# Two attention parts: sums of exponentials and messages from one pass of products

## The chip, the cores and the metric

The kernel runs on one core of one Trainium2 chip, in one launch. The metric is the device time in microseconds. Its four compute engines work through queues of their own, in order, and meet at semaphores: TensorE (PE: matrix products into the eight PSUM banks), VectorE (DVE), ScalarE (ACT) and GpSimd (POOL). SyncE (SP) issues transfers.

## The reference, cut to what matters

`x` is 8 blocks of 128 rows by 512 columns; eight layers follow one another. Two of them are attentions with many small heads, and the change is about these. The first ("part 1" here) has, for each of 8 batches, 16 heads of 8 channels, 512 queries and 128 keys; the second ("part 2") 32 heads of 16 channels.

```
# part 1, for each batch (D=128 channels, H=16 heads of DH=8, N=512 queries, K=128 keys)
scores = einsum('bdhn,bdhk->bhnk', qh, kh) / DH ** 0.5
prob = softmax(scores, axis=-1)
msg = einsum('bhnk,bdhk->bdhn', prob, vh)          # then merge, concatenate, MLP with batch norm, residual
# part 2, for each 128 rows (32 heads of 16, 8 key/value heads)
probs = softmax(einsum('bhqd,bhkd->bhqk', q, k) * 16 ** -0.5, axis=-1)
out = einsum('bhqk,bhkd->bhqd', probs, v)          # then Wo, residual
```

## The kernel before

Part 1 is `channel_attention` (line 204 on), part 2 is in `after_ffn` (line 1325 on); the FFN of layer 0 lies between them. The order on every engine is written out by hand.

**A slot of part 1.** The 128 channels are laid out as four groups g of 32 partitions, each with four heads h of 8 channels (16 products a batch, j = 4h + g). For batch b, TensorE computes score products as queries by keys (`pe_scores`, L332), and VectorE takes their maxima over the keys (`dve_max`, L485). The maxima are split into two bf16 parts (L489, L491), turned by four small products (`pe_max_turn`, L341) and copied by ScalarE into rows 96 to 127 of the query tile Q (`act_max_rows`, L438). Then come the turned products, keys by queries, less the maximum (`pe_turned`, L353), and their exponentials (`act_exp`, L434) into the tile PT. In slot b the turned products 0 to 15 of batch b and, four steps later, the score products of batch b + 1 alternate, in 20 steps j. A turned product waits for the exponential two before it, a score product for the maximum two before it.

**Sums and messages.** Once the four exponentials of a head number h are there, `pe_denominators` multiplies them by a block of ones, 32 rows of output for each of the four groups, into bank DEN, and `pe_messages` by the values VE, into bank PV. Both accumulate over h, so each row of DEN holds the sum that belongs to the same row of PV. In VE, only the 8 columns of head h are filled for this h; the other 24 are zero. After the fourth head `dve_normalise` takes the reciprocal of DEN in two halves of 256 columns (L499) and multiplies PV by it (L504).

**The tail.** The messages of batch b - 1 go through the MLP in slot b: x products (`pe_mlp_x`, L382) at steps 0 and 9, message products (`pe_mlp_message`, L389) at steps 5 and 10, `act_relu` after exponentials 6 and 11, output products (`pe_mlp_out`, L394) at steps 16 and 17, `dve_add` (L508) among the last maxima. Slot 0 has no tail; slot 7 has no next scores and shares its time with the turning of the FFN's input (L882); the tail of batch 7 follows it. Queries of batch b + 2 are made at step 2 (L291, L408, L467).

**GpSimd in a slot.** It masks keys (`pool_keys`, L531), copies values into VE (L538; this waits for the last message group of the slot before), and subtracts two tensors of 128x3072 for the FFN's weights (`side.pool`, L109), in this order, once a slot.

**A step of part 2** is one of `for b in range(NB + 3)`: it holds 8 turned products of block b (L1589), score products of b + 1 (L1566), queries (L1553), and products of two other layers: expert LoRA (C, of b - 1) and the last attention and the dequantised layer (D, E, of b - 2 and b - 3). `pe_values` makes the sums (L1602) and messages (L1607) of two head numbers, `dve_invert` and `dve_message` are as in part 1 (L1952, L1960), `pe_merge` (L1614) multiplies by Wo.

Of the kernel before, what the change touches and what calls it, by code (L numbers as in the profile page):

```python
# [26 lines left out]
P = 128  # L27
# [170 lines left out]
def channel_attention(nc, s, t):  # L198
# [14 lines left out]
    PV, DEN, A, X = 4, 5, 6, 7  # L213
# [9 lines left out]
    s_ready, s_taken, hi_done, max_split, max_turned, max_rows, t_ready, exp_done, den_done, pv_done, rden_done, msg_done = (  # L223
        sem("l0_" + n) for n in ("s_ready", "s_taken", "hi_done", "max_split", "max_turned", "max_rows", "t_ready", "exp_done",
                                 "den_done", "pv_done", "rden_done", "msg_done"))
# [5 lines left out]
    const_loads = [(s.ident, t["ident"]), (s.neg[96:128], t["neg4"]), (s.ones_blk[4], t["ones4"])]  # L231
    late_loads = [(s.wm0, t["wm0"]), (s.w1m0, t["w1m0"]), (s.w1x0, t["w1x0"]), (s.w2_0, t["w2_0"]), (s.ones_blk[2], t["ones2"]), (s.mask2, t["mask2"])]
# [122 lines left out]
    def pe_denominators(pe, b, p, h):  # L355
        pe.wait_ge(exp_done, b * J + 4 * h + 4)
        if h == 0:
            pe.wait_ge(msg_done, 2 * b)
            if not symbolic(b) and b == 0:
                pe.wait_ge(const_in, CONST)  # L360
# [5 lines left out]
    def pe_messages(pe, b, p, h):  # L366
        if h == 0:
            pe.wait_ge(ve_ready, b + 1)
        for g in range(4):
            last = nc.tensor.matmul(ps[32 * g:32 * g + 32, PV, :], VE[:, p, g, h, :], s.PT[:, (4 * h + g) % DEPTH, :], start=(h == 0), stop=(h == HL - 1))  # L370
        last.then_inc(pv_done, 1)
# [121 lines left out]
    def dve_normalise(dve, b):  # L493

        for half in range(2):
            part = slice(256 * half, 256 * half + 256)
            if half == 0:
                dve.wait_ge(den_done, (b + 1) * HL)
            nc.vector.reciprocal(s.rden[:, part], ps[:, DEN, part]).then_inc(rden_done, 1)  # L499
            dve.wait_ge(rden_done, 2 * b + half + 1)  # L500
            if half == 0:
                dve.wait_ge(pv_done, (b + 1) * HL)
                dve.wait_ge(h_ready, 2 * b)
            nc.vector.tensor_tensor(s.msg[:, part], ps[:, PV, part], s.rden[:, part], ALU.mult).then_inc(msg_done, 1)  # L504
# [38 lines left out]
    with nc.Block() as block:  # L543
# [33 lines left out]
        def _(pool):  # L577
# [4 lines left out]
            pool.wait_ge(s.ones_ready, CONSTANTS)  # L582
            pool_rstd(pool, 0, 1)
# [20 lines left out]
        def _(pe):  # L604
# [36 lines left out]
            def mlp(b):  # L641
                for h in range(2):
                    pe_mlp_x(pe, b, h)
                for h in range(2):
                    pe_mlp_message(pe, b, h)
# [3 lines left out]
            def slot(b, p):  # L649
                tail, ahead, next_scores = has_before(b, 1), has_after(b, 2), has_after(b, 1)  # L650
                for j in range(J + LAG):
# [36 lines left out]
                pe_denominators(pe, b, p, 2)  # L688
# [3 lines left out]
                pe_denominators(pe, b, p, 3)  # L692
                if not has_after(b, 1):
                    ffn.pe_turn(pe, 5)
                pe_messages(pe, b, p, 3)
# [6 lines left out]
        def _(act):  # L702
# [24 lines left out]
            def slot(b, p):  # L727
                for j in range(J):
                    act_exp(act, b, j)
                    if not has_before(b, 1):  # L730
# [13 lines left out]
                    elif j == 6 and has_before(b, 1):  # L744
# [6 lines left out]
            for b in range(NB):  # L751
                slot(b, b % 2)
            ffn.act_take(act, 5)
# [5 lines left out]
        def _(dve):  # L759
# [22 lines left out]
            def last_slot(b, p):  # L782
                fe.late_before_write(dve, b)
                fe.late_after_write(b, p)
                for k in range(5):
                    ffn.dve_normalise(dve, k)
                    if k:
# [11 lines left out]
            def slot(b, p):  # L799
# [6 lines left out]
                if not has_after(b, 1):  # L806
                    last_slot(b, p)
                    return
                for j in range(J):
                    if has_after(b, 1):  # L810
                        dve_max(dve, b + 1, j)
                    if has_after(b, 2) and j == 1:
# [16 lines left out]
            dve_normalise(dve, NB - 1)  # L829
            ffn.dve_normalise(dve, 6)  # L830
            ffn.dve_split(dve, 6)
# [347 lines left out]
def build(nc, t, out):  # L1179
    s = Shared()  # L1180
    with ExitStack() as top:
# [17 lines left out]
        s.ones_blk = {4: sb("ones4", [P, 4, 32])[:], 2: sb("ones2", [P, 2, 32])[:]}  # L1199
# [27 lines left out]
        with ExitStack() as phase:  # L1227
# [9 lines left out]
            s.rden, s.msg = sb("rden0", [P, 512]), sb("msg0", [P, 512])  # L1237
# [70 lines left out]
        with ExitStack() as phase:  # L1308
# [10 lines left out]
            s.rden, s.msg = s.xn[:, 0, :], s.xn[:, 1, :]  # L1319
# [5 lines left out]
def after_ffn(nc, s, t, out):  # L1325
# [6 lines left out]
    S_BANK, T_BANK, XT, PV, DEN, SMALL, Y = 0, 2, 3, 4, 5, 6, 7  # L1332
    order = [("L", 0)]
# [38 lines left out]
    s_ready, s_taken, max_split, max_turned, max_rows, t_ready, exp_done, den_done, pv_done, rden_done, msg_done = (  # L1372
# [1174 lines left out]
```

## Time and profile before

| | |
|---|---|
| median of 3 runs | 893.54 us (888.63 to 894.55) |
| the profiled execution | 900.17 us, its span 898.4 us |
| mean granted TensorE clock | 0.979 |
| TensorE busy | 829.1 us, 92% |
| VectorE busy | 584.9 us, 65% |
| ScalarE busy | 339.6 us, 38% |
| GpSimd busy | 236.8 us, 26% |

The span is from the first to the last instruction. Part 1 lies between about 36 and 252 us, part 2 between about 644 and 898 us. A record is one instruction. An fp32 product is two records of L382's kind; products with rounded fp32 inputs (L332, L353) are one. Matrix products are pipelined, so one starts before the one ahead of it has ended, and the distance between starts is what a product costs.

### The profile page before, as it was taken

Reading aid. Unit: us, or ns where it says so; the run is one execution under the profiler, and the core shown is the slowest. Engines: PE = TensorE matmul, PEld = TensorE weight load, DVE = VectorE, ACT = ScalarE, POOL = GpSimd, SP = SyncE. Lnnn points to the kernel's source line nnn. Section 1 sums busy time; section 2 is a strip of 40 time slices with the busy share of each in tenths; the row PEclk is TensorE's granted clock in tenths of the full one; section 3 lists DMA queues with packets and bytes.
Section 4 is the critical chain, followed back from the end, with each engine's and each line's share of the span. In section 5 each row is a group of like instructions: output and inputs, shape, how many; then the busy total and the mean of one; then the engine's idle time right before and its main releaser. Section 6 shows DMA issues by size and latency. Waiting matters only on the chain. (4 is left out here: it accounts for less than half of the span.)

```text
span 898.4 us, 11629 instructions
## 1 busy us (share of the span) xinstructions
PE 829.1 (92%) x3990; PEld 531.7 (59%) x3990; DVE 584.9 (65%) x1013; ACT 339.6 (38%) x578; POOL 236.8 (26%) x297
## 2 busy tenths in 40 slices
PE   7889999997989999998999898998888999999997
PEld 6634444443367778787888445875655665465444
DVE  3767777667548888884555723687557676766552
ACT  1546666665432222223332233431333333333410
POOL 3445554552012222211221002112212323231221
PEclk8989999998999999999999999999999999999999
DMA  8774444512022222223321670002331011110000
GB/s 209 255 232 162 170 167 167 176 36 94 1 69 79 93 93 94 93 74 120 136 93 47 241 281 1 1 1 51 88 122 36 19 30 48 47 27 22 12 12 24
DMA packets 34167, 83.64 MB, mean 93 GB/s; under 512 B 7170, under 2 KB 13188, under 8 KB 31012
## 3 DMA queue, kind: packets, MB, share of 16 engines
q1 hardware_dynamic: 31216, 79.34, 27.1%
q10 hardware_dynamic: 2900, 3.66, 1.4%
q8 instruction: 28, 0.46, 0.2%
q14 instruction: 23, 0.19, 0.1%
HBM read 65.54 MB, written 2.10 MB: 75 GB/s over the span
## 5 line engine op out<-in xcount | busy, mean ns | idle before, releaser
L485 DVE TENSOR_REDUCE mx<-ps 128x4 f32<-128x512 f32 x128 | 84.3, 686 | 41.2 <-PE ps L332 40.4
L865 POOL TENSOR_TENSOR RW<-RW,RB 128x1024 f32<-128x1024 f32 (+1 forms) x28 | 53.9, 1926 | 177.4 <-DMA RB<-in_base 177.4
L434 ACT ACTIVATE PT<-ps 128x512 f32<-128x512 f32 x128 | 73.6, 597 | 55.7 <-PE ps L353 55.2
L919 ACT ACTIVATE WH<-RB 128x1024 fp32r<-128x1024 f32 (+1 forms) x28 | 23.7, 848 | 146.7 <-DVE RB L929 107.0
L1771 ACT ACTIVATE PT<-ps 128x512 f32<-128x512 f32 x64 | 38.2, 596 | 99.3 <-PE ps L1589 99.2
L353 PE MATMUL ps<-Q,KB 128*128 128x512 f32 x128 | 67.0, 542 | 4.2 <-ACT Q L438 2.3
L332 PE MATMUL ps<-KB,Q 96*128 96x512 f32 x128 | 57.3, 464 | 11.5 <-DVE mx L485 7.0
L957 PE MATMUL ps<-XH,WH 128*128 128x512 f32 x208 | 65.3, 395 | 2.4 <-DVE WLO L932 2.0
L957 PE MATMUL ps<-XLO,WH 128*128 128x512 f32 x208 | 64.2, 390 | 0.0
L957 PE MATMUL ps<-XH,WLO 128*128 128x512 f32 x208 | 64.0, 389 | 0.0
L932 DVE TENSOR_TENSOR WLO<-RB,WH 128x1024 fp32r<-128x1024 f32 (+1 forms) x28 | 32.4, 1159 | 46.9 <-ACT WH L919 46.9
L2023 POOL TENSOR_TENSOR be_var<-be_mv,eps 128x1 f32<-128x1 f32 x40 | 7.9, 197 | 209.0 <-DVE be_mv L1919 208.9
L353 PEld LDWEIGHTS ps<-Q,KB 128*128 128x128 f32 x128 | 24.6, 194 | 52.7 <-ACT PT L434 32.7
L1940 DVE TENSOR_REDUCE mx<-ps 128x4 f32<-128x512 f32 x64 | 41.7, 683 | 13.1 <-PE ps L1566 10.0
L989 PE MATMUL ps<-WH,HH 128*128 128x512 f32 x112 | 45.1, 403 | 2.6 <-DVE HLO L979 2.6
L109 POOL TENSOR_TENSOR SW<-SW,SB 128x3072 f32<-128x3072 f32 x7 | 47.4, 6766 | 0.0
L531 POOL TENSOR_TENSOR KB<-KP,mask 96x512 fp32r<-96x512 f32 x32 | 32.3, 1038 | 53.7 <-PE ps L353 46.2
L957 PEld LDWEIGHTS ps<-XH,WH 128*128 128x128 f32 x208 | 38.2, 188 | 13.9 <-DVE WLO L932 4.1
L929 DVE SCALAR_TENSOR_TENSOR RB<-SG,coeff,RB 128x512 f32<-128x512 bf16 x42 | 43.1, 1053 | 2.7 <-ACT SG L910 2.7
L989 PE MATMUL ps<-WLO,HH 128*128 128x512 f32 x112 | 44.8, 400 | 0.0
L989 PE MATMUL ps<-WH,HLO 128*128 128x512 f32 x112 | 44.8, 400 | 0.0
L957 PEld LDWEIGHTS ps<-XLO,WH 128*128 128x128 f32 x208 | 39.0, 188 | 8.3
(321 smaller groups left out, 1802.0 us busy)
## 6 DMA issues: line engine op xcount, KB each, us to landing
SW<-in_w SPq DMA_DIRECT2D x7, 1536.0 KB, 6.7
SB<-in_base SPq DMA_DIRECT2D x7, 1536.0 KB, 9.9
Q<-QH SPq DMA_DIRECT2D x120, 64.0 KB, 2.0
RW<-in_w SPq DMA_DIRECT2D x14, 512.0 KB, 3.8
RB<-in_base SPq DMA_DIRECT2D x14, 512.0 KB, 4.6
Q<-QL SPq DMA_DIRECT2D x60, 64.0 KB, 2.0
RW<-in_w SPq DMA_DIRECT2D x14, 256.0 KB, 3.0
RB<-in_base SPq DMA_DIRECT2D x14, 256.0 KB, 3.3
```

The source lines that it names most:

```text
L109: nc.gpsimd.tensor_tensor(s.SW[:, p, :, :, :], s.SW[:, p, :, :, :], s.SB[:, p, :, :, :], ALU.subtract).then_inc(diff_done, 1)
L332: nc.tensor.matmul(ps[:, j % 2, :], Q[0:96, p, g, q * P:(q + 1) * P], KB[0:96, p, g, :], start=True, stop=True).then_inc(s_ready, 1)
L353: nc.tensor.matmul(ps[:, 2 + j % 2, :], KB[:, p, g, h * P:(h + 1) * P], Q[:, p, g, :], start=True, stop=True).then_inc(t_ready, 1)
L434: nc.scalar.activation(s.PT[:, j % DEPTH, :], ps[:, 2 + j % 2, :], ACT.Exp, scale=SCALE).then_inc(exp_done, 1)
L485: nc.vector.tensor_reduce(s.mx[:, q, g, 0:HL], ps[:, j % 2, :].rearrange("p (h k) -> p h k", h=HL), AX.X, ALU.max).then_inc(s_taken, 1)
L865: self.nc.gpsimd.tensor_tensor(part(s.RW, first, p), part(s.RW, first, p), part(s.RB, first, p), ALU.subtract).then_inc(self.diff_done, 1)
L929: last = v.scalar_tensor_tensor(s.RB[:, p, m, :], s.SG[:, p, m, :], s.coeff[:, first + m:first + m + 1], s.RB[:, p, m, :], ALU.mult, ALU.add)
L932: v.tensor_tensor(part(s.WLO, first, p), part(s.RB, first, p), part(s.WH, first, p).bitcast(F32), ALU.subtract).then_inc(self.wlo_done, 1)
L957: last = self.nc.tensor.matmul(self.s.ps[:, 4 * p + 2 * m + h, :], w[:, p, m, c * P:(c + 1) * P], x[:, c, 4 * h:4 * h + 4, :].rearrange("p ...
L989: last = self.nc.tensor.matmul(self.s.ps[:, q, :], tokens(h), w[:, p, 0, :], start=(not has_before(j, 1) and k == 0), stop=(not has_after( ...
L1771: nc.scalar.activation(s.PT[:, j, :], ps[:, T_BANK, :], ACT.Exp, scale=16 ** -0.5).then_inc(exp_done, 1)
L1940: nc.vector.tensor_reduce(s.mx[:, q:q + 2, g, :], ps[:, S_BANK + j % 2, :].rearrange("p (q h k) -> p q h k", q=2, h=2), AX.X, ALU.max).the ...
```

## The change

The products with ones go. The values tile VE, which had zeros beside the 8 (part 2: 16) columns of a head, now holds ones in the columns of the head that is two numbers away (`h ^ 2`; part 2: the other of two), so that one product gives 8 rows of messages and 8 rows of sums. Heads 0 and 1 accumulate in one bank, heads 2 and 3 in a second (`PV = (4, 5)`). In each bank half of each 32 rows are messages and the other half sums, and which half is which differs between the banks. The halves are then sorted: ScalarE scales the second bank by a column that is 1 in the low rows and 0 in the high ones (into `dens`) and by its complement (into `num`), and VectorE adds the first bank, scaled the other way, to each. `pe_pick` multiplies `dens` by a selecting matrix, which turns the sums to queries on partitions and leaves one column for each head (64 columns, part 2: 32). VectorE inverts these and repeats each 8 (16) times in `rrep`; `pe_spread` turns this back; VectorE multiplies it by `num`. A few steps move in the queues. Below stand, of part 1, the functions of TensorE, ScalarE and VectorE, then the new fills in GpSimd's start, and then the slots of TensorE, ScalarE and VectorE.

```diff
-    def pe_denominators(pe, b, p, h):
+    def pe_messages(pe, b, p, h):
         pe.wait_ge(exp_done, b * J + 4 * h + 4)
         if h == 0:
+            pe.wait_ge(ve_ready, b + 1)
             pe.wait_ge(msg_done, 2 * b)
...
+        elif h == 2:
+            pe.wait_ge(halves_done, 2 * b)
         for g in range(4):
-            last = nc.tensor.matmul(ps[32 * g:32 * g + 32, DEN, :], s.ones_blk[HL][:, h, :], s.PT[:, (4 * h + g) % DEPTH, :], start=(h == 0), stop=(h == HL - 1))
-        last.then_inc(den_done, 1)
...
+            last = nc.tensor.matmul(ps[32 * g:32 * g + 32, PV[h // 2], :], VE[:, p, g, h, :], s.PT[:, (4 * h + g) % DEPTH, :], start=(h % 2 == 0), stop=(h % 2 == 1))
         last.then_inc(pv_done, 1)
+
+    def pe_pick(pe, b):
+        pe.wait_ge(swapped_done, b + 1)
+        pe.wait_ge(halves_done, 2 * b + 2)
+        for c in range(4):
+            last = nc.tensor.matmul(ps[:, PV[1], 16 * c:16 * c + 16], s.dens[:, c * P:(c + 1) * P], s.pick[:, 0:16], start=True, stop=True)
+        last.then_inc(picked_done, 1)
+
+    def pe_spread(pe, b):
+        pe.wait_ge(rden_done, b + 1)
+        pe.wait_ge(num_done, b + 1)
+        for c in range(4):
+            last = nc.tensor.matmul(ps[:, PV[0], c * P:(c + 1) * P], s.rrep[:, c * P:(c + 1) * P], s.ident, start=True, stop=True)
+        last.then_inc(spread_done, 1)
...
+    def act_halves(act, b):
+        act.wait_ge(pv_done, (b + 1) * HL)
+        act.wait_ge(const_in, CONST)
+        act.wait_ge(picked_done, b)
+        nc.scalar.activation(s.dens[:, :], ps[:, PV[1], :], ACT.Identity, scale=s.low_rows).then_inc(halves_done, 1)
+        act.wait_ge(msg_done, 2 * b)
+        nc.scalar.activation(s.num[:, :], ps[:, PV[1], :], ACT.Identity, scale=s.high_rows).then_inc(halves_done, 1)
...
     def dve_normalise(dve, b):
...
+        dve.wait_ge(halves_done, 2 * b + 1)
+        nc.vector.scalar_tensor_tensor(s.dens[:, :], ps[:, PV[0], :], s.high_rows, s.dens[:, :], ALU.mult, ALU.add).then_inc(swapped_done, 1)
+        dve.wait_ge(halves_done, 2 * b + 2)
+        nc.vector.scalar_tensor_tensor(s.num[:, :], ps[:, PV[0], :], s.low_rows, s.num[:, :], ALU.mult, ALU.add).then_inc(num_done, 1)
+
+    def dve_invert(dve, b):
+        dve.wait_ge(picked_done, b + 1)
+        nc.vector.reciprocal(s.rden[:, :], ps[:, PV[1], 0:64]).then_inc(inverted, 1)
+        dve.wait_ge(inverted, b + 1)
+        dve.wait_ge(spread_done, b)
+        nc.vector.tensor_copy(s.rrep[:, :].rearrange("p (n d) -> p n d", d=8), s.rden[:, :].unsqueeze(2).broadcast_to([P, 64, 8])).then_inc(rden_done, 1)
+
+    def dve_message(dve, b):
+        dve.wait_ge(spread_done, b + 1)
+        dve.wait_ge(num_done, b + 1)
+        dve.wait_ge(h_ready, 2 * b)
         for half in range(2):
...
+            nc.vector.tensor_tensor(s.msg[:, part], ps[:, PV[0], part], s.num[:, part], ALU.mult).then_inc(msg_done, 1)
...
+            for h in range(HL):
+                at = 8 * (h ^ 2)
+                nc.gpsimd.memset(s.VE[:, :, :, h, at:at + 8], 1.0).then_inc(ve_ones, 1)
...
-                    if j == 0 and tail:
-                        pe_mlp_x(pe, b - 1, 0)
-                    elif j == 2 and ahead:
+                    if j == 2 and ahead:
                         pe_queries(pe, b + 2, p)
+                    elif j == 3 and tail:
+                        pe_pick(pe, b - 1)
                     elif j == 5 and tail:
+                        pe_spread(pe, b - 1)
+                    elif j == 7 and tail:
                         pe_mlp_message(pe, b - 1, 0)
-                    elif j == 7:
-                        pe_denominators(pe, b, p, 0)
...
-                    elif j == 11:
-                        pe_denominators(pe, b, p, 1)
-                    elif j == 13:
+                    elif j == 12:
                         pe_messages(pe, b, p, 1)
...
-                pe_denominators(pe, b, p, 2)
                 pe_messages(pe, b, p, 2)
                 if next_scores:
                     pe_max_turn(pe, b + 1)
-                pe_denominators(pe, b, p, 3)
...
+                pe_messages(pe, b, p, 3)
+                if next_scores:
+                    pe_mlp_x(pe, b, 0)
...
                 for j in range(J):
                     act_exp(act, b, j)
+                    if j == 0 and has_before(b, 1):
+                        act_halves(act, b - 1)
...
-                    elif j == 6 and has_before(b, 1):
+                    elif j == 8 and has_before(b, 1):
                         act_relu(act, b - 1, 0)
...
+                if has_before(b, 1):
+                    dve_invert(dve, b - 1)
                 for j in range(J):
                     if has_after(b, 1):
                         dve_max(dve, b + 1, j)
+                    if j == 0 and has_before(b, 1):
+                        dve_message(dve, b - 1)
```

`dve_normalise` stays ahead of the statistics (L158), so VectorE's order in a slot is: the two combinations, the statistics, the reciprocal and the copy, maximum 0, the two multiplies, maximum 1, and so on. In slot 7, which has no maxima, the reciprocal and the copy stand behind the second of the FFN's normalised blocks and the multiplies behind the third. Behind slot 7 the same functions run once more, pick ahead of the two x products and spread behind them. The constants `ones4` and `ones2` are no longer loaded; `pick`, 128x26, is.

Part 2 has the same functions with 32 columns repeated 16 times. There a step's TensorE order is: turned product 0, a turning (A), the dequantised product, **pick**, turned product 1, a turning (D), **spread**, turned product 2, the attention product of D, the merge, turned product 3 (before, the merge stood ahead of the attention product). ScalarE's two scaled copies follow exponential 0, and VectorE's combinations open the step.

## Rows read from the trace of the kernel before

**Rows 1.** The page, part 1: busy us, share of the span, instructions of each engine.
```profile
PE 829.1 (92%) x3990; PEld 531.7 (59%) x3990; DVE 584.9 (65%) x1013; ACT 339.6 (38%) x578; POOL 236.8 (26%) x297
```
**Rows 2.** Windows: us; busy us (instructions) of PE, PEld, DVE, ACT, POOL; PEclk; DMA; GB/s.
```profile
139.86:164.12 24.26, 23.15 (x119) 10.70 (x119) 17.54 (x28) 16.04 (x26) 12.44 (x13) 1.00 0.47 161
719.34:748.67 29.33, 28.31 (x158) 17.18 (x155) 20.47 (x43) 10.58 (x22) 8.16 (x17) 1.00 0.14 37
...
290.67:292.67 2.00, 0.00 (x1) 0.00 (x0) 1.28 (x2) 2.00 (x3) 0.00 (x0) 1.00 0.01 4
415.31:417.88 2.57, 0.01 (x2) 0.03 (x1) 2.46 (x3) 0.63 (x1) 0.00 (x0) 0.94 0.01 3
417.60:421.00 3.40, 3.12 (x7) 2.48 (x8) 2.45 (x4) 2.10 (x3) 0.00 (x0) 0.50 0.36 42
```
**Rows 3.** Lines, TensorE: line, out<-in, shapes, records | busy us, mean ns | idle before.
```profile
L363 PE MATMUL ps<-PT,ones 128*32 128x512 f32 x256 | 36.9, 629 | 0.0
...
L382 PE MATMUL ps<-XN,w1x 128*128 128x512 f32 x32 | 16.3, 595 | 0.0
```
**Rows 4.** Timeline, TensorE, mid-slot: start, us, operation, records [idle before <-releaser].
```profile
145.59 0.40 PE L332 MATMUL ps<-KB,Q 96*128 96x512 f32 x1
145.92 1.06 PE L363 MATMUL ps<-PT,ones 128*32 128x512 f32 x8
146.92 0.50 PE L353 MATMUL ps<-Q,KB 128*128 128x512 f32 x1
```
**Rows 5.** Timeline, all engines, the end of a slot.
```profile
137.23 0.23 DVE L491 TENSOR_TENSOR m<-mx,m 128x64 bf16<-128x64 f32 x1
...
137.94 1.87 ACT L438 ACTIVATE Q<-ps 32x2048 fp32r<-32x2048 f32 x1 [2.14 <-PE ps L341]
...
139.87 0.50 PE L353 MATMUL ps<-Q,KB 128*128 128x512 f32 x1 [0.24 <-ACT Q L438]
```
**Rows 6.** Lines, VectorE, columns as in rows 3.
```profile
L499 DVE RECIPROCAL rden<-ps 128x256 f32<-128x256 f32 x16 | 28.0, 1752 | 12.9 <-PE ps L363 12.9
...
L504 DVE TENSOR_TENSOR msg<-ps,rden 128x256 f32<-128x256 f32 x16 | 6.8, 425 | 0.6
...
L467 DVE SCALAR_TENSOR_TENSOR QL<-ps,cols,QH 128x512 fp32r<-128x512 f32 x8 | 6.0, 745 | 2.6 <-ACT QH L408 2.6
...
L457 DVE TENSOR_SCALAR XN<-X,mv,rstd 128x512 f32<-128x512 f32 x3 | 1.6, 543 | 2.0 <-POOL rstd L463 2.0
```
**Rows 7.** Lines, ScalarE, columns as in rows 3.
```profile
L434 ACT ACTIVATE PT<-ps 128x512 f32<-128x512 f32 x128 | 73.6, 597 | 55.7 <-PE ps L353 55.2
...
L408 ACT ACTIVATE QH<-ps,cols 128x512 fp32r<-128x512 f32 x8 | 5.5, 684 | 4.9 <-DMA Q<-QL 4.3 <-PE ps L291 0.5
```
**Rows 8.** Timeline, TensorE, part 2: eight records with 128x128 weights, and the next product.
```profile
728.47 1.05 PE L1652 MATMUL ps<-ctxT,WO 128*128 128x128 f32 x8
729.28 0.48 PE L1589 MATMUL ps<-Q,KB 128*128 128x512 f32 x1
```
**Rows 9.** Timeline, GpSimd: the start of the kernel, and one slot.
```profile
12.01 0.23 POOL L461 TENSOR_SCALAR var_eps<-mv 128x1 f32<-128x1 f32 x1 [4.77 <-DVE mv L452]
...
141.39 6.77 POOL L109 TENSOR_TENSOR SW<-SW,SB 128x3072 f32<-128x3072 f32 x1
```
**Rows 10.** Timeline, VectorE and GpSimd in slot 7; and L872's ns: min/median/max, first and last start.
```profile
217.93 4.68 POOL L865 TENSOR_TENSOR RW<-RW,RB 128x1024 f32<-128x1024 f32 x2
...
220.46 2.43 DVE L872 TENSOR_SCALAR xn<-X,mean,rstd 128x512 f32<-128x512 f32 x1
...
L872 DVE TENSOR_SCALAR xn<-X,mean,rstd x8: 515/538/2432, 216.6 to 255.6; 128x512 f32<-128x512 f32 x8
```
**Rows 11.** Timeline, TensorE, the end of a step of part 2.
```profile
743.68 1.06 PE L1602 MATMUL ps<-PT,ones 128*32 128x512 f32 x8
744.57 1.04 PE L1607 MATMUL ps<-PT,VE 128*32 128x512 f32 x8
745.44 0.39 PE L1576 MATMUL ps<-ident_bf,m 128*32 128x128 bf16 x4
```

More of the change, by code:

```diff
@@ L641, in mlp @@
             def mlp(b):
+                pe_pick(pe, b)
                 for h in range(2):
                     pe_mlp_x(pe, b, h)
+                pe_spread(pe, b)
                 for h in range(2):
@@ L691, in slot @@
                     pe_max_turn(pe, b + 1)
-                pe_denominators(pe, b, p, 3)
-                if not has_after(b, 1):
+                pe_messages(pe, b, p, 3)
+                if next_scores:
+                    pe_mlp_x(pe, b, 0)
+                else:
                     ffn.pe_turn(pe, 5)
-                pe_messages(pe, b, p, 3)
             for b in range(NB):
@@ L1198, in build @@
         s.ones = sb("ones", [P, P])
-        s.ones_blk = {4: sb("ones4", [P, 4, 32])[:], 2: sb("ones2", [P, 2, 32])[:]}
+        s.pick = sb("pick", [P, 26])
+        s.low_rows, s.high_rows = s.pick[:, 24:25], s.pick[:, 25:26]
         s.mask4 = sb("mask4", [96, 4])[:]
@@ L1594, in pe_values, with pe_pick, pe_spread @@
             pe.wait_ge(qlo_done, min(b + 3, NB))
-            if b >= 2:
-                pe.wait_ge(o3_added, b - 1)
-            elif b == 1:
-                pe.wait_ge(o2_added, 1)
-            else:
-                pe.wait_ge(w_added, NB)
-        for g in range(4):
-            last = nc.tensor.matmul(ps[32 * g:32 * g + 32, DEN, :], s.ones_blk[2][:, h, :], s.PT[:, 4 * h + g, :], start=(h == 0), stop=(h == 1))
-        last.then_inc(den_done, 1)
-        if h == 0:
-            pe.wait_ge(ve_ready, b + 1)
-        for g in range(4):
-            last = nc.tensor.matmul(ps[32 * g:32 * g + 32, PV, :], VE[:, b % 2, g, h, :], s.PT[:, 4 * h + g, :], start=(h == 0), stop=(h == 1))
-        last.then_inc(pv_done, 1)
+            pe.wait_ge(ve_ready, b + 1)
+        elif b >= 2:
+            pe.wait_ge(o3_added, b - 1)
+        elif b == 1:
+            pe.wait_ge(o2_added, 1)
+        else:
+            pe.wait_ge(w_added, NB)
+        for g in range(4):
+            last = nc.tensor.matmul(ps[32 * g:32 * g + 32, PV_BANK[h], :], VE[:, b % 2, g, h, :], s.PT[:, 4 * h + g, :], start=True, stop=True)
+        last.then_inc(pv_done, 1)
+    def pe_pick(pe, b):
+        pe.wait_ge(swapped_done, b + 1)
+        pe.wait_ge(halves_done, 2 * b + 2)
+        for c in range(4):
+            last = nc.tensor.matmul(ps[:, DEN, 8 * c:8 * c + 8], s.dens[:, c * P:(c + 1) * P], s.pick[:, 16:24], start=True, stop=True)
+        last.then_inc(picked_done, 1)
+    def pe_spread(pe, b):
+        pe.wait_ge(rden_done, b + 1)
+        pe.wait_ge(num_done, b + 1)
+        for c in range(4):
+            last = nc.tensor.matmul(ps[:, PV, c * P:(c + 1) * P], s.rrep[:, c * P:(c + 1) * P], s.ident, start=True, stop=True)
+        last.then_inc(spread_done, 1)
     def pe_merge(pe, b):
@@ L2117, in _ @@
             pool_keys(pool, 1)
-            link["pool"](nc.gpsimd.memset(VE[:, :, :, :, :], 0.0))
+            for h in range(2):
+                nc.gpsimd.memset(VE[:, :, :, h, 16 * (1 - h):16 * (2 - h)], 1.0).then_inc(ve_ones, 1)
+            pool.wait_ge(ve_ones, 2)
             pool_vectors(pool, 0)
@@ L2202, in _ @@
                         pe_lora(pe, n)
+                if C:
+                    pe_pick(pe, b - 1)
                 if core:
@@ L2206, in _ @@
                     pe_turn(pe, "D", b - 2)
+                if C:
+                    pe_spread(pe, b - 1)
                 if core:
                     pe_turned(pe, b, 2)
+                if D_:
+                    pe_attend(pe, b - 2)
                 if C:
                     pe_merge(pe, b - 1)
-                if D_:
-                    pe_attend(pe, b - 2)
                 if core:
@@ L2312, in _ @@
                     act_exp(act, b, 0)
+                if C:
+                    act_halves(act, b - 1)
                 if ahead:
@@ L2521, in lay_out @@
     m["bk0_rep"] = cont(np.tile(bk.reshape(1, 4, 1, 32), (1, 1, 3, 1)).reshape(1, 4, 96))
+    row = np.arange(P)
+    low = (row % 32 < 16).astype(np.float32)
+    first = lambda w: np.concatenate([np.eye(P, dtype=np.float32)[:, 32 * g + ((np.arange(0, 32, w)) ^ 16)] for g in range(4)], axis=1)
+    m["pick"] = cont(np.concatenate([first(8), first(16), low[:, None], 1 - low[:, None]], axis=1))
     for HL in (4, 2):
```

89 lines of the change are left out of this document (49 added, 40 removed).

## The prediction

> **What bounds the kernel now.** I read the page first: TensorE is busy 92% of the span, VectorE 65% [rows 1]. The windows show the same for one slot of part 1 (23.15 us of 24.26) and one step of part 2 (28.31 of 29.33), both at the full granted clock [rows 2]; a slot is the work of one batch between its first turned product and the next batch's. So TensorE's products set the pace, and the lines say what can be saved: the ones-products of L363 take 36.9 us in 32 groups of four, the x products of the tail (L382) 16.3 us for 16, each of them two records [rows 3].
>
> The timeline of one slot then says where a removed product counts. In mid-slot a group starts at 145.92 and the next turned product at 146.92, and 0.33 us pass ahead of it: with its two edges a group costs about 1.2 us instead of the plain 0.23 between two products [rows 4]. At the end of a slot it costs nothing: the maxima are split (137.23), turned, copied by ScalarE for 1.87 us, and the next slot's first product, at 139.87, waits for that copy [rows 5]. The third and fourth ones-groups of a slot lie beside this chain, and taking them out leaves the chain as long as it is.
>
> **Part 1, a middle slot.** All times are from the slot's first turned product (139.87).
> - Removed from the body: two ones-groups, 2 x 1.2 = 2.4 us. The x product of L382 (16.3/16 = 1.02 us busy, of which its successor covers some 0.15) moves from the first step of a slot to the end of the slot before, where the space of the removed groups holds it.
> - Removed from VectorE: two reciprocals of 1.75 us. The two multiplies of 0.42 stay. Added: two combinations of a PSUM and an SBUF operand, 0.75 each as L467; a reciprocal of 64 columns, 1.75 x 64/256 = 0.44 plus a fixed part, taken as 0.55; a repeating copy of 512 columns, SBUF to SBUF, 0.54 as L457 if it runs alone [rows 6].
> - Added to ScalarE: two scaled copies of 512 columns, 0.60 to 0.68 each [rows 7]. They stand between the first and the second exponential.
> - Added to TensorE: pick (pe_pick, which turns the sums) and spread (pe_spread, which turns the inverses back), each four fp32 products that load 128x128 weights, so eight records. Eight such records with 128 columns take 0.81 us from start to start and show 1.05 busy [rows 8]. Bounds 0.8 and 1.05, taken 0.9 each; pick has 16 columns instead of 128, and I give it no discount, as it loads the same weights.
>
> TensorE alone would give back 2.4 + 0.87 - 1.8 = 1.5 us in such a slot. But it executes in order, and pick and spread now stand in its queue ahead of the products that feed the exponentials and the maxima. The walk: exponential 0 ends at 1.14 (0.50 for its product [rows 5], 0.60 for itself, 0.04 between); the copies end at 1.7 and 2.25; the exponential that follows is 0.6 later than it was, and turned product 3, which waits for it, starts at 2.8. VectorE combines until 2.5 and 3.15. Pick runs from 3.1 and has landed at 4.15; the reciprocal ends at 4.75, and the copy could end at 5.35. TensorE reaches spread at 5.1, after two more pairs.
>
> The copy does not run alone. GpSimd's subtraction L109 lasts 6.77 us and starts 1.53 after the slot's first product; it follows the value copies that wait for the last message group [rows 9]. That group ends 0.86 earlier in the new order (the ones-group ahead of it is gone), so L109 covers 0.67 to 7.44. What happens to a VectorE operation from SBUF to SBUF beside such work is shown by L872: 0.54 us in the median, it took 2.43 once and ended at 222.89, 0.28 after GpSimd's pair of subtractions at 222.61 [rows 10]. The trace has no repeating copy in this place, so its wait is bounded by 0 and by 7.72 - 5.35 = 2.4 us. I take the upper end: L872 is the nearest row (same engine, size, type, both sides in SBUF, the same kind of GpSimd work). Operations that read PSUM, such as L467, keep their 0.74 beside L109. The Trainium skill (SBUF — State Buffer, Who interferes with whom) says that only the port pair shared by VectorE and GpSimd causes contention, "and it's an exclusive lock"; its VectorE: DVE Perf Modes (Mode 2×_2P) lists fp32 tensor_copy among the operations that take both ports. By that rule the sum is the one below, and with a copy left out of the rule it is the third case.
>
> With the copy ending at 7.72: spread runs 7.8 to 8.85, the multiplies 8.9 to 9.7. VectorE had its maximum 0 before them and its maximum 1 after them, until 10.3, and scores 3 waits for that: 10.4, where it was 5.73 (145.59) before [rows 4]. Behind it the queue is: the message product, which was ahead of scores 3 and is now behind (+0.86, as it streams the same 512 columns as an x product), then the old order less two ones-groups (-2.4), with some 0.3 more of waiting for maxima, as they come closer together. 10.4 - 5.73 + 0.86 - 2.4 + 0.3 = +3.4 us a slot. Without GpSimd's share it would be +1.1.
>
> Slots 1 to 6 have this: 6 x 3.4 = +20.4. Slot 0 has no message tail and loses three groups that count: 2 x 1.2, and part of one at half clock; -3. Slot 7 and the last tail lose four groups (-4.2) and gain pick and spread in the order of the FFN's turns, the copy behind GpSimd's L865, and a longer chain at the end (two copies, a combination, pick, reciprocal, copy, spread, multiply); taken as +1, between -3 and +4. The four fills of ones on GpSimd at the start fall in its 4.77 us of idling ahead of the first variance [rows 9]; they are worth nothing while that is there, some tenths otherwise. Two constant loads shrink or go, nothing waits for them.
>
> **Part 2.** A step loses two ones-groups of 0.89 us (743.68 to 744.57) and gains pick and spread, 2 x 0.9: nothing on balance [rows 11]. GpSimd is idle where the copy runs. Two stalls appear: spread waits for reciprocal and copy behind pick (about 1.2 us, covered by 0.7 us of products): +0.5, of which 0.3 takes the place of an older wait; and the turn of the maxima, at 745.44, has less ahead of it, +0.3. The merge moves behind the attention of the other layer and has slack. +0.4 a step, 7 steps: +3. The first step has groups removed and nothing added, -1.5; the one after the last has the reverse and a bare chain, +2.
>
> **Sum:** -3 + 20.4 + 1 + 3.5 = +21.9 us on the profiled execution's 900.17 (span 898.4), so 922. That execution lies 6.6 above the median; on 893.54 the sum gives 915.
>
> **The rivals.**
> 1. The forecast, 915 (908 to 920): chance 0.45.
> 2. The same and the clock falls. TensorE would idle 2.6 us in each of six slots. Idle stretches of 2.57 us ended at half clock for 3.4 us, one of 2.00 us did not [rows 2]. At half clock 3.4 us do the work of 1.7: up to 6 x 1.7 = +10, so 925. For it: the idling comes every slot, with shorter waits around it. Against: the work before and after is dense. Chance 0.20.
> 3. The copy does not wait for GpSimd. Then slots cost +1.1: -3 + 6.6 + 1 + 3.5 = +8, 901.6. For it: no row shows a copy that repeats each element, which may read in another way. Chance 0.20.
> 4. The other side: TensorE's own time decides. Place: spread in step 5 of a slot. It turns on the copy's end: if copies, combinations, pick and reciprocal are done before TensorE reaches spread at 5.1 us, no product waits. Then slots give back 1.5 (-9), slot 0 3, slot 7 and the tail 3, part 2 nothing: about -15, 878. For it: TensorE is 92% busy and its work shrinks. Against: ScalarE, VectorE and TensorE alternate five times before spread, and the sum of their durations alone is 5.35. Chance 0.12.
>
> 0.03 is left for something else. The predicted time is that of case 1. The range takes cases 1 to 3 and their bounds and leaves out case 4 and the top of case 2: 898 to 929. Case 1 alone would be 908 to 920. About 1% (9 us) is what a measurement of this kernel tells from no change. Slower by over 1% (above 902.5) are cases 1 and 2 and a third of case 3: 0.72. Within 1%: most of case 3 and the edges, 0.15. Faster: 0.13.
>
> **What would show it.** In the changed profile: slots of part 1 of 27 to 28 us at L353; the repeating copy at 2 to 3 us instead of 0.54 in slots 1 to 6, ending 0.28 after L109; TensorE idle ahead of spread, released by that copy; steps of part 2 of 29.3 to 30; pick at 0.9. If the copy is at 0.54 to 0.6, case 3 or 4 holds and the slot's length tells which. If slots carry a granted clock of 0.9, it is case 2. I would be wrong if the copies on ScalarE find a gap ahead of exponential 0, or if spread's wait turns out to be covered.

## The result and the profile after

The changed kernel takes 938.62 us in the median of 4 runs (934.58 to 944.26); the kernel before, run on the same chip, takes 894.04 (888.63 to 899.04). The ratio is 1.0487, with a 95% interval of 1.0437 to 1.0537: slower by 4.9%. The forecast was 915 with a range of 898 to 929, so the direction held and the size did not. The span of the profiled execution grew by 43.6 us, from 898.4 to 942.0, where the sum had 21.9. The profiled execution is the slowest of the four and has the lowest mean granted clock, 0.949; the fastest has 0.963.

The page of the changed kernel, busy us and share of the span, answers [rows 1]; PEclk is the granted clock of TensorE in 40 slices.

```profile
span 942.0 us, 11526 instructions
PE 843.5 (90%) x3862; PEld 564.6 (60%) x3862; DVE 582.2 (62%) x1045; ACT 358.0 (38%) x610; POOL 235.4 (25%) x302
PEclk9988889988689999999999999999989999999999
```

The mean granted clock is 0.949, where it was 0.979. The low digits but one stand in the first third of the row, and that is part 1; the one behind it lies in part 2. The windows show the same for two slots of part 1, for two stretches at half clock inside slots, and for one step of part 2 (columns as in [rows 2]):

```profile
124.08:153.40 29.32, 24.42 (x103) 13.15 (x103) 18.83 (x29) 17.24 (x28) 12.36 (x13) 0.88 0.40 135
153.40:181.85 28.45, 23.54 (x102) 12.49 (x103) 18.85 (x29) 17.25 (x28) 12.37 (x13) 0.94 0.41 139
161.10:164.50 3.40, 3.35 (x11) 2.54 (x11) 1.83 (x5) 0.60 (x1) 0.00 (x0) 0.50 0.43 170
188.40:195.20 6.80, 5.48 (x17) 4.30 (x17) 4.91 (x8) 1.19 (x2) 0.82 (x1) 0.50 0.34 143
753.53:783.12 29.59, 28.58 (x159) 18.40 (x155) 19.45 (x45) 11.74 (x25) 8.13 (x16) 1.00 0.14 36
```

A slot that took 24.26 us now takes 28.45 to 29.9, and each has 3.4 to 7.4 us at half clock. The step of part 2 took 29.33 and takes 29.59. Inside the slot that starts at 153.40, the timeline shows the new chain: VectorE, then GpSimd, then TensorE (start, us, operation, records, idle time ahead and its releaser).

```profile
155.24 0.75 DVE L514 SCALAR_TENSOR_TENSOR dens<-ps,pick,dens 128x512 f32<-128x512 f32 x1 [4.25 <-ACT dens L455]
155.91 0.74 DVE L516 SCALAR_TENSOR_TENSOR num<-ps,pick,num 128x512 f32<-128x512 f32 x1
...
157.57 0.56 DVE L520 RECIPROCAL rden<-ps 128x64 f32<-128x64 f32 x1 [0.32 <-PE ps L374]
158.16 2.90 DVE L523 COPY rrep<-rden 128x512 f32<-128x512 f32 x1
...
163.23 0.76 DVE L531 TENSOR_TENSOR msg<-ps,num 128x256 f32<-128x256 f32 x2 [1.57 <-PE ps L381]
...
154.07 6.71 POOL L109 TENSOR_TENSOR SW<-SW,SB 128x3072 f32<-128x3072 f32 x1
...
156.57 0.96 PE L374 MATMUL ps<-pick,dens 128*128 128x16 f32 x8
...
158.17 0.40 PE L333 MATMUL ps<-KB,Q 96*128 96x512 f32 x1
161.12 2.07 PE L381 MATMUL ps<-ident,rrep 128*128 128x128 f32 x8 [2.55 <-DVE rrep L523]
```

The repeating copy L523 starts at 158.16 and ends at 161.06. GpSimd's subtraction L109 ends at 160.78 (154.07 + 6.71), 0.28 earlier: the same distance that L872 had in [rows 10]. TensorE idles 2.55 us until the copy is there, and then spread (L381) takes 2.07 us for the eight records that [rows 8] had at 1.05, because the clock has fallen. All eight copies, ns in the least, the median and the most, and who waited:

```profile
L523 DVE COPY rrep<-rden x8: 426/2722/2902, 70.2 to 276.7; 128x512 f32<-128x512 f32 x8
who waited for it (us, times):
  PEld ps L381: 16.5, 6
  PE ps L381: 13.6, 6
```

Where the 43.6 us lie, from the starts of the slots and of the steps in both traces (a negative number is time saved):

```
stretch                                            forecast   measured
ahead of slot 0                                       0         -1.0
slot 0 (31.25 -> 29.84)                              -3         -1.4
slots 1 to 6 (145.2 -> 174.9)                       +20.4      +29.7
slot 7 to part 2's first product (431.5 -> 437.5)    +1         +5.9
part 2, steps 0 to 6 (189.5 -> 192.8)                +1         +3.4
part 2, step 7 to the end (64.9 -> 72.0)             +2.5       +7.0
```

### The profile page after: what moved, and what is told of

Same layout as the page of the kernel before. It is cut to its first block and busy times, and to the rows that moved or that the text cites. A ratio compares the mean times of both kernels' runs of the same rounds, so it can differ in the third digit from the quotient of the medians.

```text
span 942.0 us, 11526 instructions
## 1 busy us (share of the span) xinstructions
PE 843.5 (90%) x3862; PEld 564.6 (60%) x3862; DVE 582.2 (62%) x1045; ACT 358.0 (38%) x610; POOL 235.4 (25%) x302
## 5 line engine op out<-in xcount | busy, mean ns | idle before, releaser
L908 POOL TENSOR_TENSOR RW<-RW,RB 128x1024 f32<-128x1024 f32 (+1 forms) x28 | 52.5, 1878 | 177.5 <-DMA RB<-in_base 177.5
L333 PE MATMUL ps<-KB,Q 96*128 96x512 f32 x128 | 61.0, 492 | 12.5 <-DVE mx L504 8.4
L354 PEld LDWEIGHTS ps<-Q,KB 128*128 128x128 f32 x128 | 26.5, 214 | 43.9 <-ACT PT L445 25.5
L972 DVE SCALAR_TENSOR_TENSOR RB<-SG,coeff,RB 128x512 f32<-128x512 bf16 x42 | 46.5, 1132 | 2.3 <-ACT SG L953 2.3
L109 POOL TENSOR_TENSOR SW<-SW,SB 128x3072 f32<-128x3072 f32 x7 | 47.0, 6720 | 0.9 <-DMA SB<-in_base 0.9
L333 PEld LDWEIGHTS ps<-KB,Q 96*128 96x128 f32 x128 | 25.8, 204 | 32.3 <-DVE mx L504 17.7
```

The costliest lines, as they stand in the source:

```text
L109: nc.gpsimd.tensor_tensor(s.SW[:, p, :, :, :], s.SW[:, p, :, :, :], s.SB[:, p, :, :, :], ALU.subtract).then_inc(diff_done, 1)
L333: nc.tensor.matmul(ps[:, j % 2, :], Q[0:96, p, g, q * P:(q + 1) * P], KB[0:96, p, g, :], start=True, stop=True).then_inc(s_ready, 1)
L354: nc.tensor.matmul(ps[:, 2 + j % 2, :], KB[:, p, g, h * P:(h + 1) * P], Q[:, p, g, :], start=True, stop=True).then_inc(t_ready, 1)
L908: self.nc.gpsimd.tensor_tensor(part(s.RW, first, p), part(s.RW, first, p), part(s.RB, first, p), ALU.subtract).then_inc(self.diff_done, 1)
L972: last = v.scalar_tensor_tensor(s.RB[:, p, m, :], s.SG[:, p, m, :], s.coeff[:, first + m:first + m + 1], s.RB[:, p, m, :], ALU.mult, ALU.add)
```

## The experiments

The theory was that three things add up in part 1: the copy that GpSimd holds back, a walk of the slot that is longer even without that, and a clock that falls in the new idle time; part 2 would have its own, smaller share. Each run takes one of these away. The first four ran on one chip, where the kernel before took 898.96 (7 runs); the last three on another, where it took 895.07 (17 runs). Kernels from different chips are best compared by their ratios to the kernel before. The figures for slots and steps come from one profiled execution of each kernel.

### GpSimd's subtraction behind the copy

```
+   if has_before(b, 1):
+       pool.wait_ge(rden_done, b)
    side.pool(pool, b, b % 2)
```

> The changed kernel with one more wait: from slot 1 on, GpSimd starts its subtraction L109 only once VectorE has written the repeating copy. No instruction is changed. Theory (the copy waits for GpSimd's hold on what both use, then the idling lowers the clock): the copy takes 0.43 to 0.55 us instead of 2.90, spread starts near 5.4 us of a slot, TensorE idles under 1 us there, slots 1 to 6 last 25 to 25.7 us at granted clock 1.00, and the whole is 20 to 24 us shorter than the changed kernel: about 916. Rival (the copy is slow by itself, because it repeats each element): the copy stays at 2.9 us and the time at 938.

Measured: 916.93 us (913.76 to 921.22), ratio 1.0224 [1.0162, 1.0287]. The copies, a slot's window, and L109 in that slot:

```profile
L523 DVE COPY rrep<-rden x8: 426/428/429, 69.2 to 251.1; 128x512 f32<-128x512 f32 x8
...
139.48:164.55 25.07, 22.06 (x103) 11.35 (x103) 16.38 (x29) 17.14 (x28) 12.43 (x13) 1.00 0.46 158
189.61:215.88 26.27, 22.49 (x101) 12.51 (x101) 15.35 (x27) 16.71 (x27) 8.23 (x7) 0.94 0.11 38
...
144.75 6.73 POOL L109 TENSOR_TENSOR SW<-SW,SB 128x3072 f32<-128x3072 f32 x1 [4.56 <-DVE rrep L523]
```

With GpSimd out of the way all eight copies take 0.43 us, the slot is 25.07 at the full clock, and slots 1 to 6 together cost +6.5 over before. The third case had priced them at +6.6. That they agree so closely is partly luck: a slot at the full clock costs 0.8 more than before, where that case had 1.1, and about 1.2 of the 6.5 belongs to slot 6 (the 26.27 above), which has one half-clock stretch. GpSimd's subtraction, moved 4.6 us later, brings no new wait of any size into the slot. So the overlap with GpSimd, and what follows from it, is worth 23.1 of the 29.7 us in these slots.

### The same copy read from PSUM

```
-        nc.vector.reciprocal(s.rden[:, :], ps[:, PV[1], 0:64]).then_inc(inverted, 1)
+        nc.vector.reciprocal(ps[:, PV[1], 64:128], ps[:, PV[1], 0:64]).then_inc(inverted, 1)
...
-        nc.vector.tensor_copy(s.rrep[:, :].rearrange("p (n d) -> p n d", d=8), s.rden[:, :].unsqueeze(2).broadcast_to([P, 64, 8])).then_inc(rden_done, 1)
+        nc.vector.tensor_copy(s.rrep[:, :].rearrange("p (n d) -> p n d", d=8), ps[:, PV[1], 64:128].unsqueeze(2).broadcast_to([P, 64, 8])).then_inc(rden_done, 1)
```

> The changed kernel with part 1's reciprocals written to columns 64 to 127 of the same PSUM bank, so that the repeating copy reads PSUM instead of SBUF; GpSimd's order is untouched and L109 still runs beside it. Theory: the copy no longer waits, takes 0.65 to 0.75 us, slots last 25.2 to 25.9 us at clock 1.00, about 917. Rival 1 (a repeating copy is slow by its pattern): it stays near 2.9 us. Rival 2 (L109 holds up whatever VectorE writes to SBUF in this place): it stays near 2.9 us too, while in late_subtract it is short.

Measured: 921.27 us (919.35 to 923.48), ratio 1.0268 [1.0213, 1.0322].

```profile
L523 DVE COPY rrep<-ps x8: 691/692/693, 70.4 to 254.3; 128x512 f32<-128x512 f32 x8
...
147.11 0.69 DVE L523 COPY rrep<-ps 128x512 f32<-128x512 f32 x1
...
143.01 6.74 POOL L109 TENSOR_TENSOR SW<-SW,SB 128x3072 f32<-128x3072 f32 x1
...
142.34:167.69 25.35, 22.07 (x102) 11.33 (x102) 16.65 (x29) 17.13 (x28) 12.40 (x13) 1.00 0.45 156
```

L109 runs from 143.01 to 149.75 and covers the copy wholly, as in the changed kernel, yet the copy takes 0.69. Only its source has moved, with the reciprocal's output that fills it. So it is not that VectorE slows down beside GpSimd, nor that it cannot write to SBUF there: this SBUF-to-SBUF copy waits for GpSimd's end, and the same copy from PSUM does not. The 0.26 us that it costs more than the unhindered 0.43 shows again in the slot, 25.35 against 25.07. The whole kernel is 4 us above the 917 expected. The Trainium skill (SBUF — State Buffer, Who interferes with whom) calls the port pair that VectorE and GpSimd share "an exclusive lock". The traces agree: all six copies of slots 1 to 6 in the changed kernel end 0.28 to 0.29 us after the subtraction beside them, whether they last 2.13 or 2.90 us.

### Products that keep TensorE busy while the copy waits

```
     def pe_spread(pe, b):
+        pe.wait_ge(num_done, b + 1)
+        if b < NB - 2:
+            for _ in range(11):
+                nc.tensor.matmul(ps[:, PV[0], 0:P], s.ones[:, :], s.ones[:, :], start=True, stop=True)
         pe.wait_ge(rden_done, b + 1)
-        pe.wait_ge(num_done, b + 1)
```

> The changed kernel with 11 fp32 products of ones, 128x128 by 128 columns, ahead of spread in slots 1 to 6 (tail batches 0 to 5), written to spread's own bank and overwritten by it: some 2.4 us of TensorE work in the place of the idling. The copy still waits for GpSimd. Theory (the rest of the slots' excess over the walk of 27.7 us is the clock, which falls after the idling): the granted clock stays 1.00 in slots 1 to 6, the slots last 27.6 to 28.0 us, the whole is about 8 us shorter than the changed kernel, 930. Rival (the excess is something else and the lowered clock harms nothing, as VectorE sets the pace there): slots stay at 29.1 us, the time at 938.

Measured: 932.57 us (931.94 to 934.21), ratio 1.0394 [1.0343, 1.0445]. The changed kernel has 1.0487, so eleven useless products in each of six slots made the kernel about 0.9% faster; the two intervals overlap by a hair (1.0437 to 1.0445). The clock and the length of a slot, and the timeline of TensorE in it:

```profile
145.32:172.86 27.54, 24.51 (x124) 13.95 (x124) 18.86 (x29) 17.12 (x28) 12.36 (x13) 1.00 0.43 144
...
150.32 2.62 PE L381 MATMUL ps<-ones 128*128 128x128 f32 x22
153.04 1.16 PE L384 MATMUL ps<-ident,rrep 128*128 128x128 f32 x8
```

The copy waits as before (at most 3.22 us here), and the slot still has about the walk's length, 27.5 against 27.7, but the clock stays at full speed: the first half-clock stretch inside slots 1 to 6 comes at 205.0. Slots 1 to 6 cost +21.3 over before; the sum had +20.4 for them. The changed kernel's +29.7 is thus 6.5 of walk (with the 1.2 of slot 6), 14.8 of waiting for GpSimd, and 8.3 of clock. The clock's share is a difference of two traces; per slot it lies between 0.9 and 2.3 us. Three more kernels below have the changed kernel's part 1 unaltered, and their slots 1 to 6 cost +27.6 to +28.3, by which the share would be 6.3 to 7.0. On the other side, slot 6 kept one half-clock stretch here (28.8 us against 27.5), and the useless products held spread back by 0.5 us in slot 2 and by 1.3 in slot 6.

### Part 1 changed, part 2 as before

Part 2 keeps the ones-products, the reciprocals of 256 columns and its old order; the `ones2` tile is loaded for it.

> Part 1 as in the changed kernel, part 2 as before. By the two traces the changed kernel's 43.6 us come as -1.0 ahead of slot 0, -1.4 in slot 0, +29.7 in slots 1 to 6, +5.9 in slot 7 and the stretch to part 2, +10.4 in part 2. If these add, this kernel takes 893.5 + 33 = 927 us, and its span from the start of part 2's first step on is the 254.4 us of before. If part 2's share hangs on the phase in which it starts (clock), it differs from that by up to 4 us.

Measured: 928.50 us (925.53 to 934.47), ratio 1.0349 [1.028, 1.0418]. From part 2's first product to the end of the span are 254.4 us, the same as in the kernel before, and 264.8 in the changed one. So part 2 is worth 10.4 us of span in the profiled executions, and part 1 the rest. The ratios, 1.0487 and 1.0349, put it at some 12 us, with intervals of 4 to 6 us to either side of each. Part 1's lateness is not made up or added to behind it.

### The chain given to VectorE, and steps moved

```
    def dve_normalise(dve, b):
+       dve.wait_ge(pv_done, (b + 1) * HL)
+       dve.wait_ge(picked_done, b)
+       nc.vector.tensor_scalar(s.dens[:, :], ps[:, PV[1], :], s.low_rows, None, ALU.mult).then_inc(halves_done, 1)
+       nc.vector.tensor_scalar(s.num[:, :], ps[:, PV[1], :], s.high_rows, None, ALU.mult).then_inc(halves_done, 1)
...
-   if j == 0 and has_before(b, 1):
-       act_halves(act, b - 1)
...
-   elif j == 3 and tail:
+   elif j == (1 if next_scores else 0) and tail:
        pe_pick(pe, b - 1)
-   elif j == 5 and tail:
+   elif j == 4 and tail:
        pe_spread(pe, b - 1)
-   elif j == 7 and tail:
+   elif j == 6 and tail:
        pe_mlp_message(pe, b - 1, 0)
```

The relu moves from exponential 8 to 6, slot 7's inversion ahead of the FFN's turns, GpSimd waits for the copy as in the first experiment, and part 2 is as before.

> Part 1 with the new scheme but another order, part 2 as before. VectorE makes the two scaled copies itself as soon as the last message group has landed, while ScalarE still copies the maxima (so they no longer stand between exponentials 0 and 1); pick moves to step 1 (slot 7: step 0), spread to step 4, the message product to step 6, and GpSimd's subtraction waits for the repeating copy. Theory (what costs is the place of the chain, not its work): by the walk pick runs from 0.95, the copy ends at 3.2, spread from 3.9, nothing waits over 0.3 us, and a slot lasts 22.7 to 23.4 us against 24.25 before: 6 x -1.2, slot 0 -1.4, slot 7 and the tail 0 to +4: 885 to 893 on 893.5, a ratio of 0.990 to 1.000. Rival (VectorE, with two more operations of 0.7 us, sets the pace at the start of a slot): slots of 24.3 to 25, a ratio of 1.005 to 1.012.

Measured: 892.85 us (12 runs, 885.91 to 896.38) against 895.07, ratio 0.9967 [0.9935, 0.9998].

```profile
134.89:158.62 23.73, 21.66 (x102) 11.51 (x103) 17.69 (x32) 16.07 (x26) 12.47 (x13) 1.00 0.49 167
...
L519 DVE COPY rrep<-rden x8: 426/427/428, 66.8 to 234.8; 128x512 f32<-128x512 f32 x8
who waited for it (us, times):
  POOL SW L109: 17.6, 6
  ...
  PEld ps L381: 0.5, 1
```

A slot is 23.73 where it was 24.26 before and 25.07 with the chain through ScalarE; slots 1 to 6 together come to 3.8 less than before. TensorE no longer stands still ahead of spread. The expectation had 22.7 to 23.4 for a slot and its rival 24.3 to 25; the 23.73 lies between them, nearer the first. This is the mechanism of the fourth case, by the condition that it had named: the sums are ready before TensorE reaches spread. Its size was less: 0.6 a slot where that case had 1.5. Its median is the lowest of the study, 0.3% below the old kernel's, with an interval that hardly excludes 1: too little to be called a gain.

### VectorE's attention maximum ahead of its merge, part 2

```
    dve_message(dve, b - 1)
+   dve_attend(dve, b - 2)
    dve_merge(dve, b - 1)
    dve_moments(dve, "C", b - 1, o2_added)
-   dve_attend(dve, b - 2)
```

> The changed kernel, with one edit in part 2: on VectorE the maximum of the last attention (L2063) stands ahead of the merge's residual and its moments. In the changed kernel the attention product comes before the merge on TensorE, but its maximum still stands behind the merge on VectorE, and TensorE idles 1.17 and 1.69 us for the exponential that follows it (882 to 910 us), where it idled 0.27 and 0.80 before. Theory: these idles go, the stretch from step 7 to the end is 69 to 70 us instead of 71.9 (before: 64.9), and the middle steps do not change. Rival (the tail's excess is only pick and spread and their chain, 2 x 1.8 plus waits): it stays at 71.9.

Measured once: 941.88 us, span 939.7. Step 7 to the end takes 71.9 us (72.0 in the changed kernel), the middle steps 29.6 as there. That VectorE's order sets the length of the tail is contradicted.

### TensorE's merge ahead of its attention, part 2

```
+   if C:
+       pe_merge(pe, b - 1)
    if D_:
        pe_attend(pe, b - 2)
-   if C:
-       pe_merge(pe, b - 1)
```

> The changed kernel with the merge of part 2 ahead of the attention product on TensorE again, as before; everything else is as changed. Theory (as for max_first: what the tail lost beside pick and spread is the merge's later end, with everything that follows from it on VectorE): the stretch from step 7 to the end is 69.5 to 71 us instead of 71.9; the middle steps gain nothing or lose up to 0.5 us, as the merge then waits for the multiplies behind spread. Rival: no change in the tail, middle steps longer.

Measured once: 940.36 us, span 938.1. Step 7 to the end takes 68.7, which is 3.2 less, and a middle step takes 30.4 to 30.5, which is 0.9 more. The 3.2 look like the order's doing and are not. Two kernels above whose part 2 is that of the changed kernel, unaltered, the copy from PSUM and the useless products in part 1, have 68.7 as well. These three have the full clock from step 7's start to within 0.3 us of the end. The changed kernel, the late subtraction and the early maximum have 71.9 to 72.0, with two half-clock stretches of 3.4 us behind step 7's start (and a third in step 6). In the changed kernel they are these (the first two lines); the third line is step 7 with the useless products in part 1.

```profile
884.70:888.10 3.40, 3.40 (x9) 2.27 (x10) 0.57 (x1) 0.81 (x2) 1.21 (x1) 0.50 0.00 0
912.00:915.40 3.40, 3.40 (x11) 2.75 (x11) 2.16 (x7) 0.35 (x2) 0.79 (x3) 0.50 0.00 0
...
860.97:885.68 24.71, 22.42 (x102) 12.14 (x99) 11.60 (x31) 8.64 (x19) 4.75 (x8) 1.00 0.03 11
```

The merge itself gained nothing in step 8: it starts 7.40 us behind the dense layer's product (894.14) where it was 7.41, as it now waits for the messages:

```profile
901.54 3.70 PE L1672 MATMUL ps<-hidden_weights,xn 128*128 128x512 f32 x8 [0.85 <-DVE xn L2032]
```

The same instructions ran this stretch with half-clock stretches in some kernels and without in others, where the kernels differ only in part 1. What decides which was not found out. Part 2 as a whole gained less than its tail: 263.5 and 263.7 us in the two kernels with 68.7, against 264.8 in the changed one, since they had more half clock in steps 0 to 6 instead.

## Why the prediction was right and wrong

**What held.** The chain of the likeliest case was there as named: the copy waits for GpSimd (2.90 us, ending 0.28 behind L109), TensorE idles ahead of spread (2.55 us), VectorE takes L514 and L516 at the 0.75 of [rows 6], the reciprocal of 64 columns is 0.56 against the 0.55 taken, and pick has no discount for its 16 columns (0.96 busy for eight records and 0.81 from start to start, 0.9 taken). The walk gave a slot of 27.7 with the copy's wait and 25.35 without. At the full clock the chip had 27.5 and 25.07.

**The step that failed first: the clock was priced as a rival and left out of the likeliest sum.** Case 2 had the right cause, TensorE's idle time of 2.6 us recurring in each slot, and was given 0.20 against 0.45, on the ground that the work before and after is dense. The density did not help: all six slots had a half-clock stretch, most of them two of 3.4 us in a row. Its price, up to 10 us, agrees with the 8.3 measured for these slots (6.3 to 7.0 by the other traces); its chance was the error, and so was its place, as it was confined to slots 1 to 6. The rows in hand said otherwise: [rows 2] had half clock behind idle time of 2.57 us, and the walk put 2.6 us of idling into every slot.

**The term for slot 7 and what follows it, +1 against +5.9.** The kernel before has 17.1 us at half clock between slot 7's start and part 2, 10.2 of them in slot 7, where TensorE waits for VectorE's share of the FFN (4.9 us in two waits). The changed kernel has 30.7. The longest stretch, and the wait that it begins in:

```profile
244.31 1.12 PE L925 MATMUL ps<-ident,xn 128*128 128x128 f32 x4 [3.82 <-DVE xn L915]
...
243.00:260.10 17.10, 13.29 (x51) 9.78 (x51) 6.90 (x15) 5.67 (x11) 5.86 (x5) 0.50 0.00 0
```

Over the kernels with this order of the work, the length of the part goes with its half-clock time:

```
kernel                        at half clock   slot 7 to part 2   over before
before                           17.1 us          431.5 us           -
late subtraction                 20.5             432.7            +1.2
changed, early merge             20.5             434.3            +2.8
copy from PSUM                   23.9             435.0            +3.5
useless products                 30.9             436.8            +5.3
changed, part 1 alone            30.7             437.2            +5.7
changed, early maximum           30.7             437.7            +6.1
changed                          30.7             437.5            +5.9
```

The third row and the last are the same instructions in part 1, as their difference lies in part 2: 10.2 us less at half clock, and 3.2 us less time. The late subtraction, at 20.5, costs the +1 of the forecast, though it also moves GpSimd's work. So 3.2 to 4.7 of the 5.9 us come with the clock. The copy behind GpSimd's work, which this term had named, hardly counts here: it takes 0.76 us at 249.28 and again ends 0.28 after GpSimd's (L908).

**The term for part 2, +3.5 against +10.4.** Three things were missed. First, step 1. Every step was given +0.4, but the dense layer, whose eight products stand ahead of pick, is two batches behind the message and begins in step 3. In step 1 TensorE has little to cover the combinations, the reciprocal and the messages. The timeline of step 1, in the kernel before and then in the changed one:

```profile
664.32 0.47 PE L1589 MATMUL ps<-Q,KB 128*128 128x512 f32 x1 [0.34 <-ACT PT L1771]
665.58 0.47 PE L1589 MATMUL ps<-Q,KB 128*128 128x512 f32 x1 [0.78 <-ACT PT L1771]
666.69 5.40 PE L1614 MATMUL ps<-hidden_weights,xn 128*128 128x512 f32 x8 [0.65 <-DVE xn L1960]
```

```profile
698.67 1.06 PE L1658 MATMUL ps<-pick,xn 128*128 128x8 f32 x8 [2.39 <-DVE xn L2015]
...
700.64 2.08 PE L1665 MATMUL ps<-ident,rrep 128*128 128x128 f32 x8 [0.58 <-DVE rrep L2024]
...
703.56 5.49 PE L1672 MATMUL ps<-hidden_weights,xn 128*128 128x512 f32 x8 [0.42 <-DVE xn L2032]
```

The three waits make 3.39 us where they made 1.77, and step 1 costs +3.7. The clock has a part in that which no run separates: the step has 6.8 us at half clock (700.36 to 707.19, hence the 2.08 for spread) where it had 3.4. The missing dense layer is not the whole reason either, as step 2 lacks it too: pick waits 1.62 us there, and yet the step takes 28.0 us where it took 29.8, and the half-clock stretch of before is not in it; with one, in the kernel with the copy from PSUM, it takes 29.6. Steps 3 to 5, with the dense layer ahead, cost +0.2 each, less than the forecast; step 0 gives back 0.9 where the forecast had 1.5, and step 6 costs +1.7 with a half-clock stretch and +0.8 without. Second, the tail has two steps in which no turned product hides pick, spread and the attention, and the sum had one term of 2 us. Step 8, the kernel before and then the changed one:

```profile
857.37 3.70 PE L1669 MATMUL ps<-hidden_weights,WO 128*128 128x512 f32 x8
...
861.78 3.70 PE L1614 MATMUL ps<-hidden_weights,xn 128*128 128x512 f32 x8 [0.27 <-DVE xn L1960]
```

```profile
896.43 3.70 PE L1727 MATMUL ps<-hidden_weights,WO 128*128 128x512 f32 x8
899.97 0.95 PE L1658 MATMUL ps<-pick,xn 128*128 128x8 f32 x8
900.78 0.64 PE L1572 MATMUL ps<-ident,hidden_weights 128*128 128x128 f32 x4
901.84 1.16 PE L1665 MATMUL ps<-ident,rrep 128*128 128x128 f32 x8 [0.42 <-DVE rrep L2024]
902.83 1.06 PE L1710 MATMUL ps<-ctxT,WO 128*128 128x128 f32 x8
903.84 3.70 PE L1672 MATMUL ps<-hidden_weights,xn 128*128 128x512 f32 x8
```

From the dense layer to the merge are 4.41 us before and 7.41 after: 3.0 of the tail's 3.8 without the clock. "The merge moves behind the attention and has slack" is true of a step with scores in it and false of this one. Third, the clock again: the tail takes 72.0 with its falls and 68.7 without, 3.2 us. Steps 0 to 6 have 3.4 us more at half clock than before; the kernel with the chain on VectorE, whose part 2 is the old one, had the same 10.2 us there and took 190.8 for them where the kernel before took 189.5, so some 1.4 of the +3.4 are the clock's.

**The rest.** Slot 0 gave back 1.4 and not 3; no run took it apart. Set against the forecast of 21.9, the span's 43.6 us are 21.7 more: 9.3 in slots 1 to 6, 4.9 in slot 7 and behind it, 6.9 in part 2, 1.6 in slot 0, less 1.0 ahead of it. By these differences of traces some 16 to 18 us of the growth in this execution come with the clock (8.3, 3.2 to 4.7, and 4.6 in part 2). Only the 8.3 were tested by a run made for it; the rest is read from kernels that happened to differ. The range ended at 929 because the clock's case was cut at one kind of place and at its top.

## What to carry to other kernels

When a walk puts idle time of the size that already shows half clock in the trace into every round of a loop, the clock's price belongs in the likeliest sum, and every place where the same kind of idling grows should be listed, drains and first rounds included. An fp32 copy from SBUF to SBUF on VectorE in the middle of a chain is best placed ahead of GpSimd's long work, or made to read PSUM; here one wait on GpSimd's queue was worth 2.6% (ratios of 1.0487 and 1.0224, two chips). Before a cost is multiplied by the number of steps, look which steps lack the work that hides it: here the first with a message and the last two.

## What was not expected of the hardware

- Eleven products whose result nobody reads, 2.62 us a slot on TensorE, made the kernel about 0.9% faster (ratios of 1.0394 and 1.0487, two chips), by keeping the granted clock at 1.00 in five of six slots where it had been 0.88 to 0.94.
- The clock's falls moved in places that no edit had touched: from step 7 of part 2 to the end, the same instructions in the same order took 71.9 to 72.0 us in two kernels and 68.7 in two others, which differ from them in part 1 alone.
- GpSimd's subtraction itself pays nothing for the meeting: 6.72 us in the mean with a copy waiting for it, 6.74 with none. All the waiting is VectorE's.
